# Column halves of a dense output tile computed side by side in two PSUM banks, with the same weights

## The chip, the cores and the metric

One Trainium2 chip, one of its cores. The metric is the device time of one execution in microseconds (us), as the median of several runs. Engine names follow the profile: PE is TensorE (matmuls), PEld its weight loads, DVE VectorE, ACT ScalarE, POOL GpSimd, SP SyncE, whose queue (SPq) issues most of the DMAs.

## What is computed

Two attention layers over an image of 8 batches, 512 channels and 32 x 32 = 1024 positions, in fp32:

```python
# layer 0, per batch
h = group_norm(x)                                  # 32 groups
q, k, v = split(qkv_w @ h + qkv_b)                 # 512 x 1024 each, 8 heads of 64
attn = softmax(scale * q.T @ k)                    # per head, 1024 x 1024
x = x + proj_w @ (v @ attn.T) + proj_b
# layer 1, per batch
q, k = Wq @ x + bq, Wk @ x + bk                    # 64 x 1024 each, one head
x = gamma * ((Wv @ x + bv) @ softmax(q.T @ k).T) + x
```

## The kernel before, in words

The kernel runs layer 0 for all 8 batches, then layer 1 for all 8 (`layer0` from L50, `layer1` from L716). It is written by hand, engine by engine: each engine has one program, whose order is the order of the text, and the engines wait for one another by counting semaphores.

Dense products are made at more than one fp32r matmul's precision: each operand is split into a high and a low part, and a tile is the sum of three products, high x high, high x low and low x high (`THREE`). The contraction of 512 channels is cut into KC = 4 tiles of 128. So an output tile of 128 x 512, which fills one PSUM bank, takes 4 x 3 = 12 matmuls. There are 8 banks. The 1024 positions are two column halves (HALVES = 2, BANK = 512 columns each).

**Layer 0, one batch.** TensorE first makes the values in 8 items (L668 to L681), then queries and keys in QK_ITEMS = 16 items (L562 to L575, called at L683 to L688 and L658): item i is output tile i // 2 and column half i % 2, and goes to bank i % 8. Tiles alternate between queries and keys of a pair of heads. Each item is read out of its bank twice: ScalarE makes its rounded high part (`qk_hi`, L301 to L308) and VectorE the rest (`qk_lo`, L492 to L498), into staging buffers of two slots each (`qk_stage`, slot i % 2). SP then stores both parts to DRAM (L201 to L207), item after item; ScalarE may write a slot again only when the store of item i - 2 has landed (L305, L306). In the same loop SP issues other loads behind the stores: at items 1 and 2 the values of two heads (L209 to L213), and at items 5 to 10 the six loads that build the stacked queries and keys of head 0 (`load_stack`, L184 to L190, called at L220):

```python
for i in range(QK_ITEMS):
    ...
    if 5 <= i < 11:
        ...
        load_stack(slice(0, HD), 0, i - 5)
```

TensorE's wait for these six loads stands ahead of item 14, and the first scores with it (L684 to L687); ScalarE takes the first exponential at the same place in its order (L323 to L326), VectorE the first row maximum (L535 to L538). Item 15 is made inside the first step of the attention (L656 to L658). The attention then runs head by head: `scores` (L577: four matmuls with one tile of queries as weights into two banks, two column halves times two parts of the keys), a row maximum on VectorE (L434), the exponential on ScalarE (L280), `transposes` of the probabilities (L585, L588), copies out of PSUM (L292, L473), and the products with the values (L601).

At the end of a batch the projection (`project`, L604 to L615, called at L646, L655 and L702 to L712) runs k tile by k tile over 8 items, output tile j // 2 and half j % 2, each in its own bank j. On the last k tile each item signals `pj_ready` to VectorE (`project_out`, L507); on the others the last item signals `pj_read` to ScalarE, which may then overwrite that k tile's input with the next batch's (L329 to L335). VectorE takes outputs 0 to 3, then the last split of the next batch's input, then outputs 4 to 7 (L548 to L555).

**Layer 1, one batch.** Queries and keys are 64 rows each and share one output tile: two column halves, 24 matmuls (L1021 to L1028, called at L1091). For each half ScalarE copies the queries and the keys out (L884 to L889) and VectorE makes the low parts (L978 to L984); SP then issues three DMAs per half that stack the parts in SBUF (L821 to L826). Before them in SP's queue stand the last result's store, and loads of the residual and of the next batch's x (L797, L801). TensorE makes values meanwhile (three items between L1094 and L1097), and waits for all six stacking DMAs ahead of its first scores (L1099).

Of the kernel before, what the change touches and what calls it, by code (L numbers as in the profile page):

```python
# [27 lines left out]
P = 128  # L28
B, C, N = 8, 512, 1024
KC = C // P  # L30
# [19 lines left out]
def layer0(nc, x, w_qkv, w_proj, gn_scale, gn_bias, b_qk, b_v, b_proj, eye, x1_dram):  # L50
# [4 lines left out]
    with ExitStack() as ctx:  # L55
# [108 lines left out]
        with nc.Block() as block:  # L164
# [394 lines left out]
            def _(pe):  # L559
                THREE = ((0, 0), (0, 1), (1, 0))  # L560

                def queries_keys(b, i):  # L562

                    tile, half = i // 2, i % 2
                    col = ((tile % 2) * 4 + tile // 2) * P
                    if i < 4:
                        pe.wait_ge(v_done, b * V_ITEMS + 5 + i)
                    if i >= 8:
                        pe.wait_ge(qk_lo_done, b * QK_ITEMS + i - 7)
                    for k in range(KC):  # L570
                        for n, (w, h) in enumerate(THREE):
                            last = nc.tensor.matmul(ps[:, i % 8, :], wq[w][:, k, col:col + P],  # L572
                                                    ho[h][:, k, half * BANK:(half + 1) * BANK],
                                                    start=(k == 0 and n == 0), stop=(k == KC - 1 and n == 2))
                    last.then_inc(qkv_ready, 1)  # L575

# [27 lines left out]
                def project(k, items):  # L604

                    for j in items:
                        o, half = j // 2, j % 2
                        for n, (w, h) in enumerate(THREE):
                            last = nc.tensor.matmul(ps[:, j, :], wp[w][:, k, o * P:(o + 1) * P],
                                                    ho[h][:, k, half * BANK:(half + 1) * BANK],  # L610
                                                    start=(k == 0 and n == 0), stop=(k == KC - 1 and n == 2))
                        if k == KC - 1:
                            last.then_inc(pj_ready, 1)
                        elif j == PJ_ITEMS - 1:
                            last.then_inc(pj_read, 1)  # L615

                def pair_steps(s0, u0, back, pair, first, last):
                    for i in range(2 * QT):
# [37 lines left out]
                        if first and i == 0:  # L656
                            scores(s0 + 2, 0, 2)
                            queries_keys(b, QK_ITEMS - 1)  # L658
                        if first and i == UNIT - 1:
# [7 lines left out]
                with pe.Fori(0, B) as b:  # L667
# [15 lines left out]
                    for i in range(QK_ITEMS - 1):  # L683
                        if i == QK_ITEMS - 2:  # L684
                            pe.wait_ge(qk_lo_done, b * QK_ITEMS + 10)
                            pe.wait_ge(qk_loaded[0], (b * PAIRS + 1) * 96)
                            scores(b * STEPS, 0, 0)  # L687
                        queries_keys(b, i)  # L688
                    pe.wait_ge(w_lo_done, 3)
# [26 lines left out]
def layer1(nc, x1_dram, w_qk, w_v, b_qk, b_v, gamma, eye, out):  # L716
# [5 lines left out]
    with ExitStack() as ctx:  # L722
# [69 lines left out]
        with nc.Block() as block:  # L792
# [225 lines left out]
            def _(pe):  # L1018
                THREE = ((0, 0), (0, 1), (1, 0))

                def queries_keys(b, half):  # L1021
                    for k in range(KC):
                        if half == 0:
                            pe.wait_ge(x_lo_done, b * KC + k + 1)
                        for n, (w, h) in enumerate(THREE):
                            last = nc.tensor.matmul(ps[:, half, :], wqk[w][:, k, :], xs[h][:, k, half * BANK:(half + 1) * BANK],
                                                    start=(k == 0 and n == 0), stop=(k == KC - 1 and n == 2))
                    last.then_inc(qk_ready, 1)  # L1028

# [60 lines left out]
                with pe.Fori(0, B) as b:  # L1090
                    for half in range(HALVES):  # L1091
                        queries_keys(b, half)
                    pe.wait_ge(setup_done, 1 + KC)
# [77 lines left out]
```

## Time and profile before

| | |
|---|---|
| time, median of 3 runs | 3026.34 us (3021.8 to 3027.57) |
| the profiled execution: its own time, as the span of its instructions | 3021.7 us |
| instructions | 49011 |
| TensorE matmuls: busy, share, count | 2942.0 us, 97%, 16896 |
| weight loads: busy, share, count | 2203.2 us, 73%, 16896 |
| VectorE busy | 1886.3 us, 62% |
| ScalarE busy | 1288.3 us, 43% |
| GpSimd busy | 270.3 us, 9% |
| DMA moved | 355.26 MB, mean 118 GB/s |
| granted TensorE clock | 9 tenths or more in 39 of 40 slices of the span, 8 in one |

Layer 0 takes about three quarters of the span and layer 1 the rest. A matmul's row gives its start and a modelled end; matmuls overlap, so their pace is read from one start to the next and not from the duration. Idle time stands in square brackets behind a row, with what ended it.

### The profile page before, as it was taken

How to read it: one execution, taken by the hardware profiler on the slowest of the kernel's cores; microseconds unless marked ns; L12 is line 12 of the kernel's file. 1: busy time of each engine (PE TensorE's matmuls, PEld its weight loads, DVE VectorE, ACT ScalarE, POOL GpSimd, SP SyncE). 2: the span in 40 equal slices, each digit the busy share in tenths (PEclk: the TensorE clock that was granted, in tenths of full speed). 3: DMA queues.
4: the chain of work that ended last, by engine and by line, in shares of the span. 5: the costliest groups of instructions: out<-in, count | busy, mean ns of one | idle time of the engine just before them, and what ended most of it. 6: DMA issues, size and time to landing. Idle time of an engine off the chain costs nothing. (4 is left out here: it accounts for less than half of the span.)

```text
span 3021.7 us, 49011 instructions
## 1 busy us (share of the span) xinstructions
PE 2942.0 (97%) x16896; PEld 2203.2 (73%) x16896; DVE 1886.3 (62%) x2891; ACT 1288.3 (43%) x2251; POOL 270.3 (9%) x517
## 2 busy tenths in 40 slices
PE   6999999999999999999999999999997999999999
PEld 5766866776677667767766776677666888888887
DVE  5677377647755774677377647755776555655555
ACT  2554255335524551554155335524553233333323
POOL 0011011101110110011011101110110000000000
PEclk9999999999999999999999999999998999999999
DMA  5542554274336435642554274336434322222332
GB/s 188 172 98 78 189 144 94 80 218 109 76 106 209 98 70 164 172 97 78 185 146 95 78 218 110 77 106 210 99 69 143 94 72 77 75 78 73 94 94 69
DMA packets 268256, 355.26 MB, mean 118 GB/s; under 512 B 157728, under 2 KB 158496, under 8 KB 268064
## 3 DMA queue, kind: packets, MB, share of 16 engines
q1 hardware_dynamic: 251680, 319.24, 36.6%
q0 software_dynamic: 16384, 33.59, 4.9%
q8 instruction: 105, 1.72, 0.3%
q14 instruction: 87, 0.71, 0.1%
HBM read 195.44 MB, written 117.44 MB: 104 GB/s over the span
## 5 line engine op out<-in xcount | busy, mean ns | idle before, releaser
L434 DVE TENSOR_REDUCE neg_max<-ps 128x1 f32<-128x1024 f32 x512 | 624.1, 1219 | 68.6 <-PE ps L581 68.6
L280 ACT ACTIVATE pr<-ps,neg_max 128x1024 f32<-128x1024 f32 x512 | 569.3, 1112 | 22.2 <-DVE neg_max L434 22.2
L292 ACT ACTIVATE pt<-ps 128x512 f32<-128x512 f32 x512 | 306.5, 599 | 626.6 <-PE ps L588 626.6
L588 PEld LDWEIGHTS ps<-ident,pr 128*128 128x128 f32 x4096 | 445.8, 141 | 156.4 <-issue 95.4
L588 PE MATMUL ps<-ident,pr 128*128 128x128 f32 x4096 | 552.1, 278 | 7.9 <-ACT pr L280 7.9
L601 PE MATMUL ps<-pt,v_sb 128*64 128x256 f32 x4096 | 549.7, 391 | 0.0
L473 DVE COPY pt<-ps 128x512 f32<-128x512 f32 x512 | 352.9, 689 | 280.8 <-PE ps L588 280.8
L581 PE MATMUL ps<-k_hh,q_st 128*128 128x512 f32 x1024 | 446.3, 436 | 0.0
L601 PEld LDWEIGHTS ps<-pt,v_sb 128*64 128x64 f32 x4096 | 250.4, 136 | 254.0 <-issue 176.4
L581 PE MATMUL ps<-k_ll,q_st 128*128 128x512 f32 x1024 | 401.7, 392 | 0.0
L260 POOL DMA_DIRECT2D ho_hi<-o_stage x256 | 132.7, 518 | 1986.2 <-DVE o_stage L455 1840.0
L307 ACT ACTIVATE qk_stage_hi<-ps,par 128x512 fp32r<-128x512 f32 x128 | 88.2, 689 | 420.6 <-PE ps L572 367.2
L496 DVE SCALAR_TENSOR_TENSOR qk_stage_lo<-ps,par,qk_stage_hi 128x512 fp32r<-128x512 f32 x128 | 96.0, 750 | 254.2 <-ACT qk_stage_hi L307 254.2
L581 PEld LDWEIGHTS ps<-k_ll,q_st 128*128 128x128 f32 x1024 | 194.3, 190 | 22.4
L581 PEld LDWEIGHTS ps<-k_hh,q_st 128*128 128x128 f32 x1024 | 193.4, 189 | 22.8
L1084 PE MATMUL ps<-l_pt_hi,vt_hi 128*128 128x512 f32 x512 | 202.3, 395 | 0.0
L1084 PE MATMUL ps<-l_pt_hi,vt_lo 128*128 128x512 f32 x512 | 200.0, 391 | 0.0
L1084 PE MATMUL ps<-l_pt_lo,vt_hi 128*128 128x512 f32 x512 | 199.4, 389 | 0.0
L572 PE MATMUL ps<-ho_hi,wqkv_lo 128*128 128x512 f32 x512 | 199.3, 389 | 0.0
L572 PE MATMUL ps<-ho_lo,wqkv_hi 128*128 128x512 f32 x512 | 199.2, 389 | 0.0
L572 PE MATMUL ps<-ho_hi,wqkv_hi 128*128 128x512 f32 x512 | 199.2, 389 | 0.0
L678 PE MATMUL ps<-wqkv_hi,ho_hi 128*128 128x512 f32 x256 | 101.3, 396 | 39.0 <-DVE ho_lo L503 34.5
(110 smaller groups left out, 3805.2 us busy)
## 6 DMA issues: line engine op xcount, KB each, us to landing
k_hh<-k_hi_scratch SPq DMA_DIRECT2D x128, 256.0 KB, 4.9
k_ll<-k_lo_scratch SPq DMA_DIRECT2D x128, 256.0 KB, 5.8
xb<-x SPq DMA_DIRECT2D x36, 512.0 KB, 8.4
x_res<-x_scratch SPq DMA_DIRECT2D x66, 256.0 KB, 3.2
v_scratch<-v_stage SPq DMA_DIRECT2D x64, 256.0 KB, 2.8
q_hi_scratch<-qk_stage_hi SPq DMA_DIRECT2D x64, 256.0 KB, 2.1
q_lo_scratch<-qk_stage_lo SPq DMA_DIRECT2D x64, 256.0 KB, 2.4
v_sb<-v_scratch SPq DMA_DIRECT2D x64, 256.0 KB, 2.9
```

The source lines that it names most:

```text
L260: pool.dma_start(dst.bitcast(F32), src.bitcast(F32)).then_inc(o_moved[slot], 16)
L280: nc.scalar.activation(pr[:, t % 2, :], ps[:, S_BANK + 2 * (t % 2):S_BANK + 2 * (t % 2) + 2, :].rearrange("p a n -> p (a n)"), ACT.Exp, bi ...
L292: nc.scalar.activation(pt[:, (i // UNIT) % 2, 0:4, (i % UNIT) * P:(i % UNIT + 1) * P], ps[:, T_BANK, :].rearrange("p (k q) -> p k q", k=4) ...
L434: nc.vector.tensor_reduce(neg_max[:, t % 4:t % 4 + 1], ps[:, S_BANK + 2 * (t % 2):S_BANK + 2 * (t % 2) + 2, :].rearrange("p a n -> p (a n) ...
L473: nc.vector.tensor_copy(pt[:, m % 2, 4:8, (i % UNIT) * P:(i % UNIT + 1) * P], ps[:, T_BANK + 1, :].rearrange("p (k q) -> p k q", k=4)).the ...
L496: nc.vector.scalar_tensor_tensor(qk_stage[1][:, i % 2, :], ps[:, i % 8, :], bqk_sb[:, col:col + 1], qk_stage[0][:, i % 2, :].bitcast(F32), ...
L572: last = nc.tensor.matmul(ps[:, i % 8, :], wq[w][:, k, col:col + P], ho[h][:, k, half * BANK:(half + 1) * BANK], start=(k == 0 and n == 0) ...
L581: last = nc.tensor.matmul(ps[:, S_BANK + 2 * (t % 2) + half, :], q_st[:, e, t * P:(t + 1) * P], k_parts[:, e, half * BANK:(half + 1) * BAN ...
L588: last = nc.tensor.transpose(ps[:, T_BANK + j, k * P:(k + 1) * P], pr[:, t % 2, (4 * j + k) * P:(4 * j + k + 1) * P], ident[:])
L601: nc.tensor.matmul(ps[c * HD:(c + 1) * HD, O_BANK + par, 0:UQ], v_sb[:, e, k, :], pt[:, par, k, c * UQ:(c + 1) * UQ], start=(k == 0), stop ...
L678: last = nc.tensor.matmul(ps[:, i % 4, :], ho[h][:, k, i * P:(i + 1) * P], wq[w][:, k, 2 * C:3 * C], start=(k == 0 and n == 0), stop=(k == ...
L1084: last = nc.tensor.matmul(ps[:, O_BANK + j % 2, :], vt[v][:, k, c * P:(c + 1) * P], pt[p][:, unit, k, :], start=(k == 0 and n == 0), stop= ...
```

## The change

Three helpers of TensorE's program are reordered. In layer 0 `queries_keys` takes a pair of items, the two column halves of a tile, and alternates between their two banks: for each k tile and each of the three products, the half 0 matmul and then the half 1 matmul, with the same weights. The waits of both items come ahead of the pair. Items 14 and 15 are still made alone. `project` takes the two halves of an output tile in the same manner, and so does `queries_keys` of layer 1. Number and shape of the matmuls, the banks, and the programs of the other engines stay as they are; each item still signals at its own last matmul.

```diff
--- before.py
+++ after.py
@@ -559,20 +559,24 @@
             def _(pe):
                 THREE = ((0, 0), (0, 1), (1, 0))
 
-                def queries_keys(b, i):
-
-                    tile, half = i // 2, i % 2
+                def queries_keys(b, items):
+
+                    for i in items:
+                        if i < 4:
+                            pe.wait_ge(v_done, b * V_ITEMS + 5 + i)
+                        if i >= 8:
+                            pe.wait_ge(qk_lo_done, b * QK_ITEMS + i - 7)
+                    tile = items[0] // 2
                     col = ((tile % 2) * 4 + tile // 2) * P
-                    if i < 4:
-                        pe.wait_ge(v_done, b * V_ITEMS + 5 + i)
-                    if i >= 8:
-                        pe.wait_ge(qk_lo_done, b * QK_ITEMS + i - 7)
                     for k in range(KC):
                         for n, (w, h) in enumerate(THREE):
-                            last = nc.tensor.matmul(ps[:, i % 8, :], wq[w][:, k, col:col + P],
-                                                    ho[h][:, k, half * BANK:(half + 1) * BANK],
-                                                    start=(k == 0 and n == 0), stop=(k == KC - 1 and n == 2))
-                    last.then_inc(qkv_ready, 1)
+                            for i in items:
+                                half = i % 2
+                                last = nc.tensor.matmul(ps[:, i % 8, :], wq[w][:, k, col:col + P],
+                                                        ho[h][:, k, half * BANK:(half + 1) * BANK],
+                                                        start=(k == 0 and n == 0), stop=(k == KC - 1 and n == 2))
+                                if k == KC - 1 and n == 2:
+                                    last.then_inc(qkv_ready, 1)
 
                 def scores(s, e, t):
 
@@ -603,15 +607,16 @@
 
                 def project(k, items):
 
-                    for j in items:
-                        o, half = j // 2, j % 2
+                    for o in sorted({j // 2 for j in items}):
                         for n, (w, h) in enumerate(THREE):
-                            last = nc.tensor.matmul(ps[:, j, :], wp[w][:, k, o * P:(o + 1) * P],
-                                                    ho[h][:, k, half * BANK:(half + 1) * BANK],
-                                                    start=(k == 0 and n == 0), stop=(k == KC - 1 and n == 2))
-                        if k == KC - 1:
-                            last.then_inc(pj_ready, 1)
-                        elif j == PJ_ITEMS - 1:
+                            for half in range(HALVES):
+                                j = 2 * o + half
+                                last = nc.tensor.matmul(ps[:, j, :], wp[w][:, k, o * P:(o + 1) * P],
+                                                        ho[h][:, k, half * BANK:(half + 1) * BANK],
+                                                        start=(k == 0 and n == 0), stop=(k == KC - 1 and n == 2))
+                                if k == KC - 1 and n == 2:
+                                    last.then_inc(pj_ready, 1)
+                        if k < KC - 1 and 2 * o + 1 == PJ_ITEMS - 1:
                             last.then_inc(pj_read, 1)
 
                 def pair_steps(s0, u0, back, pair, first, last):
@@ -655,7 +660,7 @@
                             project(0, range(2, 4))
                         if first and i == 0:
                             scores(s0 + 2, 0, 2)
-                            queries_keys(b, QK_ITEMS - 1)
+                            queries_keys(b, (QK_ITEMS - 1,))
                         if first and i == UNIT - 1:
                             pe.wait_ge(qk_lo_done, b * QK_ITEMS + 16)
 
@@ -685,7 +690,9 @@
                             pe.wait_ge(qk_lo_done, b * QK_ITEMS + 10)
                             pe.wait_ge(qk_loaded[0], (b * PAIRS + 1) * 96)
                             scores(b * STEPS, 0, 0)
-                        queries_keys(b, i)
+                            queries_keys(b, (i,))
+                        elif i % 2 == 0:
+                            queries_keys(b, (i, i + 1))
                     pe.wait_ge(w_lo_done, 3)
                     pe.wait_ge(qk_lo_done, b * QK_ITEMS + 12)
                     over_pairs(pe, b, pair_steps)
@@ -1018,14 +1025,15 @@
             def _(pe):
                 THREE = ((0, 0), (0, 1), (1, 0))
 
-                def queries_keys(b, half):
+                def queries_keys(b):
                     for k in range(KC):
-                        if half == 0:
-                            pe.wait_ge(x_lo_done, b * KC + k + 1)
+                        pe.wait_ge(x_lo_done, b * KC + k + 1)
                         for n, (w, h) in enumerate(THREE):
-                            last = nc.tensor.matmul(ps[:, half, :], wqk[w][:, k, :], xs[h][:, k, half * BANK:(half + 1) * BANK],
-                                                    start=(k == 0 and n == 0), stop=(k == KC - 1 and n == 2))
-                    last.then_inc(qk_ready, 1)
+                            for half in range(HALVES):
+                                last = nc.tensor.matmul(ps[:, half, :], wqk[w][:, k, :], xs[h][:, k, half * BANK:(half + 1) * BANK],
+                                                        start=(k == 0 and n == 0), stop=(k == KC - 1 and n == 2))
+                                if k == KC - 1 and n == 2:
+                                    last.then_inc(qk_ready, 1)
 
                 def values(b, i):
                     if i >= 2:
@@ -1088,8 +1096,7 @@
 
                 pe.wait_ge(setup_done, 1)
                 with pe.Fori(0, B) as b:
-                    for half in range(HALVES):
-                        queries_keys(b, half)
+                    queries_keys(b)
                     pe.wait_ge(setup_done, 1 + KC)
                     values(b, 0)
                     pe.wait_ge(qk_lo_done, b * HALVES + 1)
```

## Rows read from the trace of the kernel before

**Rows 1.** Page, part 1: busy time, share of the span and instructions.

```profile
PE 2942.0 (97%) x16896; PEld 2203.2 (73%) x16896; DVE 1886.3 (62%) x2891; ACT 1288.3 (43%) x2251; POOL 270.3 (9%) x517
```

**Rows 2.** Timeline of TensorE, layer 0, last batch: start us, us, engine, line, operation.

```profile
2063.83 0.39 PE L572 MATMUL ps<-ho_hi,wqkv_lo 128*128 128x512 f32 x1
...
2070.18 0.39 PE L581 MATMUL ps<-k_hh,q_st 128*128 128x512 f32 x1
...
2071.08 0.39 PE L572 MATMUL ps<-ho_hi,wqkv_hi 128*128 128x512 f32 x1
```

**Rows 3.** Groups by line and form, scores: matmuls (PE) and weight loads (PEld).

```profile
L581 PE MATMUL ps<-k_hh,q_st 128*128 128x512 f32 x1024 | 446.3, 436 | 0.0
...
L581 PEld LDWEIGHTS ps<-k_hh,q_st 128*128 128x128 f32 x1024 | 193.4, 189 | 22.8
```

**Rows 4.** Timeline of all engines, layer 0, fourth batch, around the first scores.

```profile
931.36 0.34 SPq L206 DMA_DIRECT2D k_lo_scratch<-qk_stage_lo  x1
...
931.74 0.48 SPq L190 DMA_DIRECT2D k_ll<-k_lo_scratch  x1
...
934.86 0.69 ACT L307 ACTIVATE qk_stage_hi<-ps,par 128x512 fp32r<-128x512 f32 x1 [2.15 <-DMA k_lo_scratch<-qk_stage_lo]
...
937.26 0.39 PE L581 MATMUL ps<-k_hh,q_st 128*128 128x512 f32 x1
...
937.46 0.69 ACT L307 ACTIVATE qk_stage_hi<-ps,par 128x512 fp32r<-128x512 f32 x1 [1.91 <-PE ps L572]
...
941.12 0.19 ACT L280 ACTIVATION_READ_ACCUMULATOR pr<-ps,neg_max 128x1 f32 x1
...
941.80 1.04 PE L588 MATMUL ps<-ident,pr 128*128 128x128 f32 x8
```

**Rows 5.** Line L190, loads of one head: first batch's six; fourth batch's sixth.

```profile
DMA to landing us min/median/max: 3.3/3.6/4.0
...
DMA to landing us min/median/max: 4.0/4.0/4.0
```

**Rows 6.** Timeline of all engines, layer 1, second batch, queries and keys to scores.

```profile
2403.25 0.98 SPq L797 DMA_DIRECT2D x_sb<-x_scratch  x2
...
2404.00 0.69 ACT L888 ACTIVATE l_q_st<-ps,l_par 64x512 fp32r<-64x512 f32 x1 [1.32 <-PE ps L1026]
...
2404.45 0.50 SPq L826 DMA_DIRECT2D l_q_st<-q_lo  x1
...
2405.48 0.76 DVE L982 SCALAR_TENSOR_TENSOR l_k_ll<-ps,l_par,l_k_hh 64x512 fp32r<-64x512 f32 x1
...
2407.82 0.60 SPq L826 DMA_DIRECT2D l_k_ll<-l_k_ll  x1
...
2413.00 0.50 PE L1044 MATMUL ps<-l_k_hh,l_q_st 128*128 128x512 f32 x1 [0.88 <-DMA l_k_ll<-l_k_ll]
```

**Rows 7.** Chain that ended last, layer 1, first, second and fourth batch.

```profile
2323.25 2.30 DMA l_k_ll<-l_k_ll
...
2407.82 5.14 DMA l_k_ll<-l_k_ll
...
2588.82 1.72 PE ps L1044 x4
...
2590.54 3.79 PE ps L1035 x12
```

**Rows 8.** Page, part 6: DMA issues, KB each, median us to landing.

```profile
k_ll<-k_lo_scratch SPq DMA_DIRECT2D x128, 256.0 KB, 5.8
```

**Rows 9.** Timeline of VectorE, layer 0, first batch, copies of the values.

```profile
46.60 0.69 DVE L534 TENSOR_TENSOR v_stage<-ps,bv_row 128x512 f32<-128x512 f32 x1 [2.02 <-PE ps L678]
```

**Rows 10.** Timeline of VectorE and ScalarE, layer 0, end of the first projection.

```profile
305.54 2.72 DVE L510 SCALAR_TENSOR_TENSOR pt<-ps,par,pt 128x512 f32<-128x512 f32 x4
...
308.59 1.33 ACT L313 ACTIVATE ho_hi<-xb,par 128x512 fp32r<-128x512 f32 x2 [4.29 <-PE ps L609]
```

**Rows 11.** Waits of all engines: us in total, times, longest us.

```profile
PE ps L1044 <- DMA l_k_ll<-l_k_ll: 9.2, 7, 2.5
```

## Prediction, made before the changed kernel ran

> **What bounds the kernel now.** I read the page first for the busiest engine, then the groups by line for counts and durations, then the timeline around the points where the changed stages hand over to the next one, then the waits and the chain. TensorE is busy for 97% of the span [rows 1]: what counts is how fast its matmuls follow one another, and where it stands still. The changed stages hold 2496 matmuls: per batch 192 for queries and keys and 96 for the projection in layer 0, and 24 in layer 1, times eight batches. 2304 of them get a neighbour with the same weights; items 14 and 15 of each batch in layer 0 stay single.
>
> **The matmuls themselves.** Ahead of the scores, 28 dense matmuls of queries and keys start from 2063.83 on, and the first of the scores at 2070.18: 6.35 us over 28 steps, 226.8 ns from one to the next [rows 2]. In that stretch the weights change at two of three steps, and the output bank every twelve. The four score matmuls behind it all use one stationary tile (q_st), and change the bank after two; they take 0.90 us to the next dense one, 225 ns each [rows 2]. So the trace already has the pattern that the change makes, and it runs at the same pace. Nor does a repeated tile drop its weight load: the scores have as many loads as matmuls, 1024 for 1024 in the half that is shown [rows 3]. I cost the new order inside the stage at nothing: no instruction is added or removed, and a bank switch costs nothing. A bound from the other side is in the rivals.
>
> The Trainium skill ("TensorE: Matmul & The Clock Gate", Part 2, step 1) says that weights loaded once may serve many matmuls, and its section "Back-to-back issue gap" gives 216 ns for an isolated matmul of 512 columns; as an estimate by that page, 2304 x 11 ns would be 25 us gained. The scores of this trace, with one tile in four matmuls, do not agree.
>
> **Queries and keys, layer 0.** What moves is when an item is ready. Before, item i ends after 12(i+1) matmuls; after, both items of a pair end with the pair, the even one a matmul earlier. An even item is thus 11 matmuls later, 11 x 226.8 = 2.49 us, an odd one is not moved by TensorE. SP's queue takes the items in order: two stores per item, and from item 5 on one of the six loads of head 0's stack behind each. The sixth load (L190) stands behind the stores of item 10, an even one. TensorE waits for all six (qk_loaded) before the first scores, and has nothing else to do there, since item 14 is queued behind them.
>
> In the fourth batch the sixth load is issued at 931.74 and the scores start at 937.26 without a wait [rows 4]. It landed after 4.0 us [rows 5], at 935.74: 1.5 us to spare. Moved by 2.49 us it is issued at 934.23 and lands at 938.23; a wait that a DMA ends lasts some 0.04 us more (landing 2407.82 + 5.14, start 2413.00 [rows 6, 7]). Scores at 938.27 mean 1.01 us of standing TensorE. The same sum for the other seven batches gives 0.7 to 1.5 us; the eight together 10.0 us. Bounds: with the 3.3 us that the fastest of these loads took in the first batch [rows 5] the wait is 0.3 us, 2.5 us in all; with 5.8, the median of this load over the whole kernel [rows 8], it is 2.8 us, 22.5 in all. I take 4.0 because it is the same load at the same place with the same stores around it.
>
> A second leg ends near the same point. ScalarE copies items 12 and 13 before it can take the first exponential, through two staging slots that must be stored first. The store of item 10 took 3.50 us from its second issue to the copy that it released (931.36 to 934.86 [rows 4]). After, item 11's stores come behind the sixth load: second issue about 934.23 + 0.92 = 935.15, landed 938.65, so item 13's copy starts 1.2 us later than at 937.46 [rows 4]. Its chain (copy, VectorE's copy, row maximum, exponential) ended at 941.12 + 0.19, and would end at 942.55. TensorE gets to the transposes that need it at 941.80 now, and 1.01 us later at 942.81 [rows 4]. Covered, by the first leg's own delay; if that shrinks, up to 1 us of this one comes out. I add nothing.
>
> **At the start of the stage** pair (0, 1) waits for six value copies where item 0 waited for five. At 46.60 VectorE stands waiting for TensorE's seventh value item [rows 9], so six are done by then; the eighth, which pair (2, 3) needs, follows within the 5.4 us of pair (0, 1). Items from 8 on wait for copies eight items old. Nothing.
>
> **Projection.** On the last k tile output 0 is ready two matmuls later and output 2 as well, outputs 1 and 3 not. VectorE starts on the first four at 305.54 and takes them in 2.72 us; TensorE's stage ends at about 308.59, so output 3 is ready 12 matmuls earlier, near 305.87, in either order [rows 10]. VectorE reaches the third at 306.9. All are there in time, and the last outputs and the signals to ScalarE stand where they stood. Nothing.
>
> **Queries and keys, layer 1.** Half 0 is now ready one matmul ahead of half 1 instead of twelve. In the batch shown half 1 was ready at 2404.00; ScalarE's four copies now start at 2403.77 and run 0.70 us apart, so that VectorE's second copy ends near 2405.98 and the fourth near 2407.5 instead of 2406.24 [rows 6]. SP, which took 3.37 us from the first of its six stacking transfers (2404.45) to the start of the last (2407.82), starts at about 2406.07 and issues the last at 2409.44, 1.62 us later [rows 6]. TensorE waits for it: 0.88 us in this batch. If the transfer again takes 5.14 us [rows 7], the wait grows by 1.62. If it takes the 2.30 us of the first batch [rows 7], where no input loads ran beside it, it lands at 2411.74, before TensorE is ready at 2412.12, and 0.88 us are gained. The loads of x are issued at 2403.25 [rows 6], so a later transfer meets less of them; with nothing nearer I take the middle, +0.37 us. Seven batches wait there (the first does not): +2.6 us, bounds -6.2 and +11.3.
>
> **Sum.** 10.0 + 2.6 = 12.6 us. The profiled span of 3021.7 us lies 0.1 us under the shortest of the three runs and 4.6 under their median, so I add to the median: 3026.3 + 12.6 = **3038.9 us**, 0.4% slower. A measurement of this kernel tells about 0.2%, 6 us, from no change.
>
> **Rivals.**
> *Shared weights do speed the array.* Place: the 2304 paired matmuls. If each came at 512 columns through a 2.4 GHz array, 213.3 ns, 13.5 ns each or 31 us would go, and with the waits above the kernel ends at 3008. It decides from 5.5 ns per matmul on (12.6 us over 2304). Against it: the scores [rows 2, 3]. For it: only that their groups are short. The rule cited above from the Trainium skill is this one. Chance 0.07.
>
> *The loads land sooner, and little is lost.* At 3.3 us per load layer 0 loses 2.5 us, with layer 1's 2.6 that is 3031. For it: TensorE has waited for none of these loads so far, and they are short of 4 us in the first batch [rows 5]. Against it: the 4.0 us was measured with the same neighbours. It decides from a landing of some 3.4 us downwards. The Trainium skill ("DMA: Bandwidth & Descriptors", section "Anatomy of one DMA — SWDGE (gpsimd) path") fits 2.0 us plus bytes at 436 GB/s, for GpSimd's path; as an estimate by that page 256 KB land in 2.6 us, and the wait would be gone. The rows show 3.3 to 4.0 us on SP's queue [rows 5]. Chance 0.20.
>
> *The new waits cost clock.* After the wait in layer 1 that ended at 2588.82, four scores and twelve values took 1.72 + 3.79 us [rows 7], where 16 matmuls at 226.8 ns make 3.63: TensorE had stood still, and ran partly at the lower of its two clock levels behind it, for 1.9 us more. If that followed all 15 longer waits, 28 us would be added: 3067. It decides where TensorE stands long enough to lose its level. Against it: it came behind one of seven such waits, which average 1.3 us and reach 2.5 [rows 11], and layer 0's would be 0.7 to 1.5 us. Chance 0.11.
>
> **How the numbers follow.** The forecast as worked out has 0.62. Its own bounds reach from -3.7 to +33.8 us, ends that need every unknown on one side. Eight in ten: 3027 to 3056; left out are the shared weights, the upper part of the clock case and the tips of the bounds. Faster by over 0.2%: 0.08 (shared weights, and a corner where both landings are short); within: 0.18; slower: 0.74.
>
> **What would show it.** Right: the spacing in L572, L609 and L1026 stays at 227 ns with the counts of weight loads unchanged; a new wait of about 1 us ahead of the first L581 of each batch, ended by the load of k_ll; the issues of L826 later by 1.6 us against the last L1026 matmul. Wrong: a spacing under 222 ns; no wait on that load, which would mean that it landed in under 3 us; or a wait that is there but is made up later in the batch, which I see no room for with TensorE at 97%.

## The result, and the profile after the change

The changed kernel takes **3042.41 us** in the median (six runs, 3035.72 to 3049.89), the kernel before 3025.54 in six runs of its own (3021.8 to 3028.68). The ratio is 1.0057, with a 95% interval of 1.0043 to 1.0072: slower by 0.57%, 16.9 us. The profiled execution took 3040.8 us with a span of 3038.6, also 16.9 above the span of before. So the two traces differ by as much as the medians do; each is one execution, that of before the fastest of its six.

The page, and then the waits of TensorE (each line: who waits for whom, total us, how many times, the longest):

```profile
span 3038.6 us, 49011 instructions
...
PE 2949.9 (97%) x16896; PEld 2205.7 (73%) x16896; DVE 1885.5 (62%) x2891; ACT 1284.8 (42%) x2251; POOL 269.7 (9%) x517
...
L683 PE MATMUL ps<-wqkv_hi,ho_hi 128*128 128x512 f32 x256 | 103.8, 405 | 41.6 <-DVE ho_lo L503 41.6
```

```profile
PE ps L683 <- DVE ho_lo L503: 41.6, 8, 26.0
...
PE ps L592 <- ACT pr L280: 10.1, 22, 0.6
PE ps L585 <- DMA k_ll<-k_lo_scratch: 9.7, 8, 1.7
PE ps L1052 <- DMA l_k_ll<-l_k_ll: 3.3, 7, 1.0
```

As many matmuls, as many weight loads as before [rows 1]. A new wait stands ahead of the first scores of each batch (L585, eight times), the wait for layer 1's stack fell from 9.2 to 3.3 us [rows 11], and ScalarE's first probabilities are late more often (L592: 7.9 us, 16 times, before).

Where layer 1 begins is its first matmul of queries and keys, here in the timeline of before and then of after:

```profile
2306.23 0.80 PE L1026 MATMUL ps<-xs_hi,wqk_hi 128*128 128x512 f32 x1 [14.69 <-DVE xs_lo L969]
```

```profile
2331.86 0.79 PE L1033 MATMUL ps<-xs_hi,wqk_hi 128*128 128x512 f32 x1 [15.29 <-DVE xs_lo L976]
```

So layer 0 lost 25.6 us, and layer 1, from there to the end of the span, took 706.8 us instead of 715.5: it gained 8.7. The small net change is the difference of two larger ones.

**The handover from the dense stage to the attention** is the first part of layer 0's loss. The fourth batch after the change, to be laid beside [rows 4], with everything 9.10 us later at the stage's start (908.28, where before the first L572 matmul started at 899.18):

```profile
908.28 0.62 PE L575 MATMUL ps<-ho_hi,wqkv_hi 128*128 128x512 f32 x2
...
940.05 0.42 SPq L206 DMA_DIRECT2D q_lo_scratch<-qk_stage_lo  x1
...
943.33 0.48 SPq L190 DMA_DIRECT2D k_ll<-k_lo_scratch  x1
943.45 0.69 ACT L307 ACTIVATE qk_stage_hi<-ps,par 128x512 fp32r<-128x512 f32 x1 [1.79 <-DMA q_lo_scratch<-qk_stage_lo]
...
945.32 0.43 SPq L206 DMA_DIRECT2D k_lo_scratch<-qk_stage_lo  x1
...
947.37 0.50 PE L585 MATMUL ps<-k_hh,q_st 128*128 128x512 f32 x1 [0.85 <-DMA k_ll<-k_lo_scratch]
...
948.56 0.69 ACT L307 ACTIVATE qk_stage_hi<-ps,par 128x512 fp32r<-128x512 f32 x1 [1.46 <-DMA k_lo_scratch<-qk_stage_lo]
...
952.21 0.19 ACT L280 ACTIVATION_READ_ACCUMULATOR pr<-ps,neg_max 128x1 f32 x1
...
952.53 0.87 PE L592 MATMUL ps<-ident,pr 128*128 128x128 f32 x6 [0.34 <-ACT pr L280]
```

The sixth load is issued at 943.33, and the scores start at 947.37, 39.09 us after the stage's start instead of 38.08. The way from there to the first transposes also grew, from 4.54 to 5.16 us: ScalarE's copy of item 13 (948.56) had to wait for the store of item 11 (945.32), whose own copy (943.45) had waited for the store of item 9 (940.05). The same two distances, from the starts of these matmuls, summed over the eight batches:

| kernel | first L575 to first scores | first scores to first transposes | change against before |
|---|---|---|---|
| before | 304.6 us | 36.3 us | |
| after | 315.6 us | 41.3 us | +11.0 and +4.9 = 15.9 us |

The idle times of the waits come to less (9.7 and 10.1 - 7.9): they count from a matmul's modelled end, and the four scores behind the wait take 1.03 us where they took 0.91.

**The clock behind a batch's boundary**, where TensorE goes from one batch's projection to the next batch's values, is the second part. The first value matmuls of two later batches, in the timeline, and the windows from there on (PE busy and count, ..., and behind POOL the granted clock as a share):

```profile
599.45 0.79 PE L683 MATMUL ps<-wqkv_hi,ho_hi 128*128 128x512 f32 x1 [2.48 <-DVE ho_lo L503]
600.03 0.63 PE L683 MATMUL ps<-wqkv_lo,ho_hi 128*128 128x512 f32 x1
...
886.39 0.49 PE L683 MATMUL ps<-wqkv_hi,ho_hi 128*128 128x512 f32 x1 [2.03 <-DVE ho_lo L503]
886.72 0.39 PE L683 MATMUL ps<-wqkv_lo,ho_hi 128*128 128x512 f32 x1
```

```profile
599.40:606.20 6.80, 6.75 (x23) 5.49 (x24) 2.49 (x4) 0.00 (x0) 0.00 (x0) 0.75 0.54 200
886.30:893.10 6.80, 6.71 (x30) 5.56 (x31) 2.98 (x5) 0.00 (x0) 0.00 (x0) 1.00 0.56 205
```

Behind the first, half of the stretch ran at 1.2 GHz instead of 2.4 (a mean of 0.75), and 23 matmuls were made where the second made 30. The value stage took 23.46 us instead of 21.89. That happened at 4 of 7 boundaries, 6.3 us in all, and at none in the profiled execution of before, where TensorE stood as long: here its timeline and window at the same boundary.

```profile
593.65 0.49 PE L678 MATMUL ps<-wqkv_hi,ho_hi 128*128 128x512 f32 x1 [2.40 <-DVE ho_lo L503]
```

```profile
593.60:600.40 6.80, 6.75 (x30) 5.60 (x31) 2.58 (x4) 0.00 (x0) 0.00 (x0) 1.00 0.54 200
```

The boundary waits themselves came to 41.6 us instead of 39.0, with the first batch's wait at the start of the kernel, 26.0 against 25.3, counted in. In the five kernels of the experiments whose queries and keys of layer 0 are as before, and that have no filler, they are 39.4 to 41.9, so 2.6 us is no effect of the change that this can show. 15.9 + 6.3 + 2.6 is 24.8 of layer 0's 25.6 us.

**Layer 1**, the second batch, beside [rows 6]:

```profile
2427.62 0.98 SPq L804 DMA_DIRECT2D x_sb<-x_scratch  x2
...
2428.14 0.69 ACT L895 ACTIVATE l_q_st<-ps,l_par 64x512 fp32r<-64x512 f32 x1 [23.71 <-PE ps L1033]
...
2433.50 0.60 SPq L833 DMA_DIRECT2D l_k_ll<-l_k_ll  x1
...
2437.11 0.50 PE L1052 MATMUL ps<-l_k_hh,l_q_st 128*128 128x512 f32 x1 [0.61 <-DMA l_k_ll<-l_k_ll]
```

The last stacking transfer is issued 5.88 us after the loads of x (4.57 before), but it now lands after 3.56 us, and after 3.16 to 4.00 in the seven batches with loads of x ahead of it, where before it took 5.14, and 4.89 to 6.94. So it lands 9.44 us after the loads instead of 9.71: the later start is paid back by a faster transfer. The DMA view of both kernels has it in the median of these transfers (KB each, median us from issue to landing), before and then after:

```profile
l_k_ll<-l_k_ll SPq DMA_DIRECT2D x16, 128.0 KB, 5.3
```

```profile
l_k_ll<-l_k_ll SPq DMA_DIRECT2D x16, 128.0 KB, 3.2
```

TensorE's waits shrink by 5.9 us, and the stretch at the lower clock at 2588 of before [rows 7], 1.9 us, is not there.

### The profile page after: what moved, and what is told of

Read it like the earlier page. It is cut to its first block and busy times, and to the rows that moved or that the text cites. A ratio compares the mean times of both kernels' runs of the same rounds, so it can differ in the third digit from the quotient of the medians.

```text
span 3038.6 us, 49011 instructions
## 1 busy us (share of the span) xinstructions
PE 2949.9 (97%) x16896; PEld 2205.7 (73%) x16896; DVE 1885.5 (62%) x2891; ACT 1284.8 (42%) x2251; POOL 269.7 (9%) x517
## 5 line engine op out<-in xcount | busy, mean ns | idle before, releaser
L592 PE MATMUL ps<-ident,pr 128*128 128x128 f32 x4096 | 552.6, 278 | 10.3 <-ACT pr L280 10.1
L592 PEld LDWEIGHTS ps<-ident,pr 128*128 128x128 f32 x4096 | 445.3, 141 | 161.2 <-issue 101.2
L585 PE MATMUL ps<-k_hh,q_st 128*128 128x512 f32 x1024 | 447.2, 437 | 9.7 <-DMA k_ll<-k_lo_scratch 9.7
L585 PE MATMUL ps<-k_ll,q_st 128*128 128x512 f32 x1024 | 401.8, 392 | 0.0
L585 PEld LDWEIGHTS ps<-k_hh,q_st 128*128 128x128 f32 x1024 | 193.3, 189 | 35.6 <-DMA k_ll<-k_lo_scratch 13.0
L585 PEld LDWEIGHTS ps<-k_ll,q_st 128*128 128x128 f32 x1024 | 194.3, 190 | 22.1
L575 PE MATMUL ps<-ho_hi,wqkv_hi 128*128 128x512 f32 x512 | 163.0, 389 | 0.0
L575 PE MATMUL ps<-ho_hi,wqkv_lo 128*128 128x512 f32 x512 | 162.9, 389 | 0.0
L575 PE MATMUL ps<-ho_lo,wqkv_hi 128*128 128x512 f32 x512 | 162.9, 389 | 0.0
L683 PE MATMUL ps<-wqkv_hi,ho_hi 128*128 128x512 f32 x256 | 103.8, 405 | 41.6 <-DVE ho_lo L503 41.6
```

Of the source, the lines that this page charges most:

```text
L585: last = nc.tensor.matmul(ps[:, S_BANK + 2 * (t % 2) + half, :], q_st[:, e, t * P:(t + 1) * P], k_parts[:, e, half * BANK:(half + 1) * BAN ...
L592: last = nc.tensor.transpose(ps[:, T_BANK + j, k * P:(k + 1) * P], pr[:, t % 2, (4 * j + k) * P:(4 * j + k + 1) * P], ident[:])
L683: last = nc.tensor.matmul(ps[:, i % 4, :], ho[h][:, k, i * P:(i + 1) * P], wq[w][:, k, 2 * C:3 * C], start=(k == 0 and n == 0), stop=(k == ...
```

## The experiments

Theory: the loss lies in layer 0's queries and keys, through the handover; layer 1's reorder is worth a little; projection and shared weights are worth nothing. The rivals were that the pairs themselves run at another pace, that the clock is the cause, and that TensorE's own order in layer 1 gives the gain. The medians are of 5 to 11 runs, each group against the kernel before on the same chip.

### 1 to 3: one part undone, one part alone

The first is the changed kernel with layer 0's queries and keys item by item again (the lines with a minus of that helper in the diff above). The second and third are the kernel before, with that helper alone, or layer 1's alone, in pairs; of each, only the lines of its calls stand here:

```diff
-                        queries_keys(b, i)
+                            queries_keys(b, (i,))
+                        elif i % 2 == 0:
+                            queries_keys(b, (i, i + 1))
```

```diff
-                    for half in range(HALVES):
-                        queries_keys(b, half)
+                    queries_keys(b)
```

> The changed kernel with queries and keys of layer 0 made item by item again; projection and layer 1 stay paired. Theory (the loss is the handover of layer 0's queries and keys to the first scores, and layer 1 gained): no wait of TensorE for the sixth load of head 0, layer 1's wait for the stacking transfer stays near 3.3 us in all, and the time is 4 to 9 us below the kernel before, 3017 to 3022 us. Rival (alternating banks slows the paired matmuls themselves): projection and layer 1 still pay, so the time is at or above the kernel before, 3026 us or more, with a spacing over 227 ns in their lines.

> The kernel before with only queries and keys of layer 0 paired. Theory: it carries the whole loss, some 16 us at the handover (about 10 of them the wait for the sixth load, the rest the transposes behind it and the restart of TensorE) and up to 7 us where the clock is lower behind the batch boundary; 3040 to 3050 us, that is at or above the changed kernel, since layer 1's gain is missing. Rival (the loss is spread over the three stages): clearly less than the changed kernel, 3030 to 3036 us.

> The kernel before with only layer 1's queries and keys paired. Theory: the stacking transfers are issued later but meet less of the loads of x and end no later, so the waits for them fall from 9.2 to about 3 us and one stretch of lower clock goes; 3017 to 3022 us. Rival (the gain in layer 1 came by chance from one execution): no difference from the kernel before, 3026 us, and waits of 8 us or more again.

| kernel | median, us | ratio to before | 95% interval |
|---|---|---|---|
| layer 0's queries and keys undone | 3020.75 | 0.9988 | 0.9979 to 0.9997 |
| layer 0's queries and keys alone | 3044.50 | 1.0061 | 1.0047 to 1.0075 |
| layer 1 alone | 3019.58 | 0.9981 | 0.9972 to 0.9990 |

The waits of TensorE in the second and the third of them:

```profile
PE ps L585 <- DMA k_ll<-k_lo_scratch: 11.0, 8, 1.9
...
PE ps L1050 <- DMA l_k_ll<-l_k_ll: 6.8, 8, 1.1
```

```profile
PE ps L588 <- ACT pr L280: 7.9, 16, 0.6
...
PE ps L1045 <- DMA l_k_ll<-l_k_ll: 0.9, 3, 0.4
```

Layer 0's queries and keys carry all of the loss, and layer 1 alone is faster than before. With the first helper undone, the wait on the load is gone, and layer 1's stack wait, expected near 3.3 us, is 0.5 us.

Layer 1 alone gains 5.0 us by the medians (3024.61 on that chip), less than the 8.7 of the two traces. The split of 25.6 and 8.7 belongs to two executions: in the six traces whose queries and keys of layer 0 are as before and that have no filler, layer 1 begins at 2306.23 to 2311.62 us, and in the three whose layer 1 is as before it takes 711.4 to 715.5. The kernel before's trace has the shortest layer 0 and the longest layer 1 of these, so against the others layer 0 loses less than 25.6 us and layer 1 gains less than 8.7.

### 4: the six loads one item earlier

The changed kernel, with the loads behind items 4 to 9, so that the sixth no longer stands behind an even item's stores.

```diff
-                        if 5 <= i < 11:
-                            if i == 5:
+                        if 4 <= i < 10:
+                            if i == 4:
...
-                            load_stack(slice(0, HD), 0, i - 5)
+                            load_stack(slice(0, HD), 0, i - 4)
```

> The changed kernel with the six loads of head 0 issued behind items 4 to 9 in place of 5 to 10, so that the sixth stands behind an odd item again. Theory (two legs end near the same point, the load and the chain through the staging slots): the wait for the load is gone, 9.7 us, but the transposes wait longer in its place, 0.5 to 1 us per batch; 4 to 8 us less than the changed kernel, 3034 to 3038 us. Rival one (the load alone is the cause): all of the handover's 16 us come back, 3025 to 3028 us. Rival two (the loads wait on the stores of items 0 to 3 and gain nothing): 3042 us as the changed kernel.

Measured: 3030.81 us, ratio 1.0021 (1.0011 to 1.0030), below the range that was expected. Its waits, and the first batch's handover in its timeline:

```profile
PE ps L592 <- ACT pr L280: 16.3, 24, 1.4
```

```profile
87.33 0.39 PE L585 MATMUL ps<-k_hh,q_st 128*128 128x512 f32 x1
...
89.23 0.69 ACT L307 ACTIVATE qk_stage_hi<-ps,par 128x512 fp32r<-128x512 f32 x1 [1.01 <-DMA k_lo_scratch<-qk_stage_lo]
...
93.20 1.09 PE L592 MATMUL ps<-ident,pr 128*128 128x128 f32 x8 [1.18 <-ACT pr L280]
```

The wait on the load is gone, the scores start 38.08 us after the stage's start as before, and TensorE stands ahead of the transposes instead: 46.0 us from scores to transposes over the eight batches, where the kernel before has 36.3. So the handover still costs 9.7 us: of the 15.9 a good third was the load's alone, the rest moved to the staging slots. The median fell by more than that 6.2. The clock differs from one execution to the next (the profiled one of this kernel has the lower level behind six of its seven boundaries), so the difference of the medians is not a clean price.

### 5: three staging slots

The fourth kernel again, with three slots in each staging buffer, so that ScalarE's copy of item i waits for the store of item i - 3.

```diff
-        qk_stage = [sb(f"qk_stage_{p}", [P, 2, BANK], F32R) for p in ("hi", "lo")]
+        qk_stage = [sb(f"qk_stage_{p}", [P, 3, BANK], F32R) for p in ("hi", "lo")]
...
-                    if i >= 2:
-                        act.wait_ge(qk_stored[i % 2], b * 16 * QK_ITEMS + (i // 2) * 32)
+                    if i >= 3:
+                        act.wait_ge(qk_stored[i % 3], b * (32 * PER[i % 3]) + (i // 3) * 32)
```

> The changed kernel with the six loads one item earlier and with three staging slots for queries and keys in place of two. Theory (behind the load the staging slots held the first exponential back): the transposes' wait falls from 16 us in all to near the 8 us of the kernel before, and the time by 5 to 9 us against the kernel with the earlier loads alone; with layer 1's gain it ends at 3020 to 3027 us. Rival (two evictions in a row are what delays the exponential, whatever the slots): waits and time as with the earlier loads alone, 3031 us.

Measured: 3025.38 us, ratio 1.0000 (0.9991 to 1.0009). ScalarE's waits for a staging slot, in the kernel before, in the changed kernel and then in this one:

```profile
ACT qk_stage_hi L307 <- DMA k_lo_scratch<-qk_stage_lo: 39.8, 16, 3.3
...
ACT qk_stage_hi L307 <- DMA q_lo_scratch<-qk_stage_lo: 13.6, 9, 2.1
```

```profile
ACT qk_stage_hi L307 <- DMA k_lo_scratch<-qk_stage_lo: 73.6, 34, 5.2
...
ACT qk_stage_hi L307 <- DMA q_lo_scratch<-qk_stage_lo: 25.3, 14, 2.5
```

```profile
ACT qk_stage_hi L308 <- DMA k_lo_scratch<-qk_stage_lo: 2.5, 6, 0.8
```

Scores and transposes are back to 304.6 and 37.5 us, 1.1 us over before. ScalarE's waits for slots were 53.4 us before the change, 98.9 after, and are 2.5 here. Both legs of the handover are shown by removal. With them gone layer 1 begins at 2311.73 us, 20.1 earlier than in the changed kernel and at the upper end of where it begins with layer 0's queries and keys as before, so beyond the 1.1 us no loss of layer 0 is left that these traces could tell. What this kernel lacks is about half of layer 1's gain: its layer 1 takes 711.1 us, its stack wait is 6.7 us, and the last transfer takes 3.33 to 4.24 us there. Why, with a layer 1 program that is the same, stays open; the buffers lie elsewhere in SBUF.

### 6: a filler in the boundary wait

Eight extra matmuls ahead of the wait for the next batch's input; the item that owns the bank overwrites their result.

```diff
                     pe.wait_ge(pj_done, b * PJ_ITEMS + 1)
+                    for _ in range(8):
+                        nc.tensor.matmul(ps[:, 0, :], wq[0][:, 0, 0:P], wq[0][:, 0, 0:BANK], start=True, stop=True)
```

> The changed kernel with eight extra matmuls of 512 columns per batch of layer 0, whose result is overwritten, in the wait at the batch boundary (ahead of the next batch's first value item); 8 x 0.227 = 1.8 us of work where TensorE stood for 1.9 to 2.5 us. Theory (the clock falls because TensorE stands there): no stretch of lower clock behind a boundary in layer 0, and 4 to 8 us less than the changed kernel, 3034 to 3038 us. Rival (the lower clock has another cause than that wait): stretches as before, 3042 us or more.

> The kernel before with layer 1's queries and keys paired and with the eight extra matmuls per batch boundary of layer 0. Theory: layer 1's gain of 5 to 7 us and no lower clock in layer 0; the kernel with layer 1 paired lost at most one stretch of it, so 3015 to 3020 us, the lowest of all. Rival (the extra matmuls outlast the wait and cost time): 3022 us or more.

With the whole change: 3038.09 us, ratio 1.0044 (1.0031 to 1.0058). On layer 1 alone: 3019.49 us, 0.9980 (0.9970 to 0.9989), the same as without it. The boundary of above in the timeline of the first, and its window:

```profile
597.67 1.97 PE L722 MATMUL ps<-wqkv_hi 128*128 128x512 f32 x8
600.27 0.49 PE L683 MATMUL ps<-wqkv_hi,ho_hi 128*128 128x512 f32 x1 [0.63 <-DVE ho_lo L503]
```

```profile
599.40:606.20 6.80, 6.17 (x28) 4.91 (x27) 3.36 (x6) 0.00 (x0) 0.00 (x0) 1.00 0.64 238
```

TensorE stands 0.63 us instead of 2.48, and in this execution no boundary has a stretch at the lower level. Its span of 3030.4 is 8.2 us under that of the changed kernel. But the five executions range from 3032.58 to 3042.79, and the interval overlaps that of the change without the filler. So the filler took the cost of the clock away in the execution that was profiled; that it does so in general is not shown. The mean granted clock of the five is 0.995 to 0.997, against 0.991 to 0.996 in the changed kernel's six, which speaks for it; their median time is just above the range that was expected.

### 7: layer 1's stack late, TensorE untouched

The kernel before, with SP waiting for both halves ahead of the six transfers, which copies only the timing that the change gives them.

```diff
-                        sp.wait_ge(qk_lo_done, b * 2 + half + 1)
+                        sp.wait_ge(qk_lo_done, b * 2 + 2)
```

> The kernel before, TensorE's order untouched, with only SP changed in layer 1: it issues the first half's three stacking transfers when the second half is ready too, about 1.9 us later. Theory (layer 1's gain is one of transfer timing alone): the waits of TensorE for them fall from 9.2 us to 1 to 4 us, and the time to 3017 to 3022 us. Rival (the paired matmuls gave it): waits of 9 us or more, since the transfers start later, and 3025 to 3035 us.

Measured: 3020.50 us, ratio 0.9981 (0.9972 to 0.9990), the same as layer 1's reorder alone.

```profile
PE ps L1044 <- DMA l_k_ll<-l_k_ll: 2.4, 6, 0.6
```

The gain needs no paired matmul: an added wait on SP's queue gives it. It is the transfers' distance from the loads of x that pays.

### 8: the projection alone

The kernel before with the paired `project` and nothing else of the change.

```diff
-                    for j in items:
-                        o, half = j // 2, j % 2
+                    for o in sorted({j // 2 for j in items}):
                         for n, (w, h) in enumerate(THREE):
+                            for half in range(HALVES):
```

> The kernel before with only the projection paired. Theory (its reordering is covered and the pace of the matmuls is the same): no difference, 3023 to 3028 us, with the same waits as in the kernel before. Rival (shared weights speed the matmuls): 768 x 11 to 13 ns, 8 to 10 us less, 3015 to 3018 us. Rival (alternating banks slows them): 3030 us or more.

Measured: 3025.44 us, ratio 1.0002 (0.9993 to 1.0011). Its timeline, where a row takes two matmuls that share their weights:

```profile
590.49 0.62 PE L610 MATMUL ps<-ho_hi,wproj_hi 128*128 128x512 f32 x2
590.94 0.61 PE L610 MATMUL ps<-ho_lo,wproj_hi 128*128 128x512 f32 x2
591.39 0.61 PE L610 MATMUL ps<-ho_hi,wproj_lo 128*128 128x512 f32 x2
```

A pair every 0.45 us is 225 ns for each, the pace of the single items [rows 2]. 768 matmuls got a neighbour with the same weights and nothing came of it. The rule of the Trainium skill ("TensorE: Matmul & The Clock Gate", Part 2, step 1), by which weights loaded once serve many matmuls, does not show in these kernels: weight loads and matmuls stay at 16896 each.

### 9: layer 1's loads of x behind the stack

The kernel before, with the two loads of x moved behind the six stacking transfers on SP's queue.

```diff
-                    for k in range(2):
-                        sp.wait_ge(x_lo_done, b * KC + k + 3)
-                        load_x(b_next, k)
-
                     for half in range(HALVES):
...
+                    for k in range(2):
+                        sp.wait_ge(x_lo_done, b * KC + k + 3)
+                        load_x(b_next, k)
```

> The kernel before with the two loads of the next batch's x in layer 1 issued behind the six stacking transfers in place of ahead of them. Theory (the loads of x in flight are what makes the stacking transfers long): the transfers land in 2 to 3.5 us, TensorE does not wait for them any more, 8 to 10 us less than the kernel before, 3015 to 3019 us. Rival (the transfers are long by themselves when six are issued together): waits of 6 us or more, 3022 to 3026 us.

Measured: **3014.95 us**, ratio 0.9970 (0.9959 to 0.9981), the fastest of all the versions, 8.7 us under the kernel before (3023.66 on that chip). Its DMA view (KB each, median us from issue to landing):

```profile
x_sb<-x_scratch SPq DMA_DIRECT2D x32, 512.0 KB, 3.9
...
l_k_ll<-l_k_ll SPq DMA_DIRECT2D x16, 128.0 KB, 2.3
```

The transfer that took 5.3 us in the median before takes 2.3, and TensorE has no wait on it in any batch. The x loads, issued 1.20 us ahead of the first stacking transfer in the second batch of before [rows 6], come 4.89 us behind it here (2407.52 and 2412.41 in SP's timeline), and no wait on them appears: they belong to the next batch. The Trainium skill ("DMA: Bandwidth & Descriptors", section "Anatomy of one DMA — SWDGE (gpsimd) path") fits 2.0 us plus the bytes at 436 GB/s for GpSimd's path, which is an estimate of 2.3 us for 128 KB; on SP's queue this run agrees, and the 5.3 us of before does not.

## Why the prediction came out as it did

The forecast was 3038.9 us, 12.6 above before; 16.9 were lost. Direction and place were right, but that the sum came near is in good part luck: in the traces the second leg (4.9 us), the clock (6.3) and the boundary waits (2.6), none of them in the sum, nearly cancel against layer 1, which came out 11.3 us better than forecast.

**Pace of the matmuls, projection, start of the stage: nothing, as forecast.** Pairs start 0.45 us apart, the projection alone gives 1.0002, and the first scores start 38.08 us into the stage wherever the load is early (experiments 4 and 5), so the start of the stage lost nothing. The rival of the shared weights is out.

**The wait on the sixth load: right, and nearly in size.** Forecast were 1.01 us in the fourth batch and 10.0 in all. The load's issue was forecast for 934.23, which is 943.33 on the later clock and what the trace has; the scores came 1.01 us late; over the eight batches it is 11.0.

**The second leg, "Covered ... I add nothing": wrong.** It cost 4.9 us with the first leg there, and 9.7 without it, where the prediction allowed "up to 1 us" a batch. The step that failed is the time of item 11's stores, which "come behind the sixth load" with a second issue at 935.15. That would be 944.25; it was 945.32, because item 11's copy itself waited for the slot of item 9 (1.79 us at 943.45). The two slots were counted for items 12 and 13 and taken as free one item earlier. Both items of a pair become ready almost together, so every odd item now queues for its slot: ScalarE's waits there nearly doubled, and a third slot ended them.

**Layer 1, +2.6: the sign was wrong.** The change put 1.3 us more between the loads of x and the last transfer (1.62 forecast), and the transfer became about 2 us shorter, which is more than the shift. The prediction had both ends of this, 5.14 and 2.30 us, and took the middle of the two totals for want of a row; the trace lies at 3.2. TensorE's waits shrank by 5.9 us, close to the lower bound of -6.2. Experiment 7 gives that gain by timing alone.

**The clock: a rival that came in part, mostly elsewhere.** It was priced behind the 15 new waits, with 1.9 us each. In the changed kernel's profiled execution none of layer 0's new waits shows it; with layer 0's pairs alone two do, in the fourth and seventh batch, where the way from scores to transposes took 6.3 us instead of some 5.0. The rest came behind the old boundary waits, 1.6 us each. Counted over the profiled executions by the granted clock: where queries and keys of layer 0 are paired and two slots stage them (the changed kernel, experiments 2 and 4), the lower level follows 14 of 21 boundaries; where they are as before and there is no filler (the kernel before and five experiments), 6 of 42; with the filler, none of 14. The mean clock of all the executions points the same way: 0.991 to 0.996 in the changed kernel and 0.993 to 0.995 in experiments 2 and 4, against 0.994 to 0.997 in the kernel before, with a median of 0.996 on each of three chips. But experiment 5, which has the same pairs and a third slot, has it behind 1 of 7 boundaries and a mean clock of 0.995 to 0.996. So the pairs alone do not bring it out. The kernels with 14 of 21 share that TensorE stands at the handover and that their batches are longer (286.7 us from boundary to boundary in the changed kernel, 283.4 before, 284.1 in experiment 5). Which of the two matters, and how it reaches a boundary some 220 us after the handover, where the standstill is no longer than before, is not settled.

In the trace's account, 15.9 of the handover, 6.3 of the clock and 2.6 of boundary waits, less 8.7 in layer 1, leave 16.1 of 16.9 us.

## What to carry to other kernels

An order that makes two results ready together bunches up what consumes them: before pairing items, follow each consumer's buffer slots two items back, not only the last one. Where a small transfer stands in a queue behind large loads that nobody needs yet, move the loads behind it: in layer 1 that gave a ratio of 0.9970 where the reorder gave 0.9981 (the two intervals overlap a little), and it needs no change on the compute engine. Weights shared by neighbouring matmuls are no gain where each matmul keeps its own weight load and its pace.

## What the runs showed of the hardware

The same copy of 128 KB from SBUF to SBUF, layer 1's last stacking transfer, takes 2.3 us on SP's queue with no large load just ahead of it (experiment 9). Where two loads of 512 KB were issued 4.3 to 4.8 us before it, it took 4.9 to 6.9 us (the kernel before, experiments 2 and 8). Where they were issued 5.9 us before, it took 3.2 to 4.0 us in the changed kernel and 2.4 to 4.2 over all the kernels with layer 1 in pairs. So a transfer started 1.3 us later landed sooner. TensorE's granted clock fell to 1.2 GHz for some microseconds behind a standstill of 2.48 us, and not behind ones of 2.03 and 2.40. Over the boundaries of all the traces it fell behind standstills of 1.89 to 2.55 us and held behind others of up to 2.54; the length of a standstill alone did not tell.
